# Weights and sum of the two experts' results moved into the experts' loop, by adding scatters, with a copy to the output behind it

## What was changed

Each row in the sorted table now carries, behind its 192 columns, the number of its output row and eight chances: the probabilities of its two picks at their experts' places, zero elsewhere. ScalarE's second copy of the normalised rows goes away, since both picks now send the same row. In the experts' loop VectorE forms each row's weight from the chances and the importance (`weigh`), and ScalarE multiplies the summed result by it (`scale`). GpSimd's scatter adds into the residual rows in DRAM; each scatter waits until the one before it has landed. `combine` is gone; when the last scatter has landed, two DMAs copy the whole sum, 5184 rows of 768 bytes, to the output. The residual rows are stored in output order already in `attention`.

```diff
+GOAL = DIM
+CHANCES = DIM + 1
+ROW = CHANCES + EXPERTS
...
-                sp.dma_start(h2_dram[bass.ds(i, 1), 0:2 * PTILE, :].rearrange("a (t p) d -> p (a t) d", t=2),
-                             h_back[0:PTILE, p, 0:2, :]).then_inc(h2_out[p], 16)
-                sp.dma_start(h2_dram[bass.ds(i, 1), 2 * PTILE:N, :].rearrange("a p d -> (a p) d"), h_back[:, p, 2, :]).then_inc(h2_out[p], 16)
+                patches = sum_dram[bass.ds(i, 1), 0:2 * PTILE, :].rearrange("a (g w) d -> w (a g) d", w=GRID)
+                for t in range(2):
+                    sp.dma_start(patches[t * TILE_COLS:(t + 1) * TILE_COLS, :, :], h_back[0:PTILE, p, t, :]).then_inc(h2_out[p], 16)
+                sp.dma_start(sum_dram[bass.ds(i, 1), 2 * PTILE:N, :].rearrange("a p d -> (a p) d"), h_back[:, p, 2, :]).then_inc(h2_out[p], 16)
...
-                sum_last(probs_now[:, :, :], of_pick[:, :, :, :].rearrange("p t k e -> p (t k) e"))
-                pool.nop(nofuse=True)
-                step(pool.tensor_copy(pick_probs[:, bass.ds(i, 1), :, :].rearrange("p i t k -> p (i t k)"), probs_now[:, :, 0]), wait=False)
-                step(pool.tensor_copy(picks[:, bass.ds(i, 1), :, :, :].rearrange("p i t k e -> p (i t) k e"), pick[:, :, :, :]), wait=False)
+                step(pool.tensor_tensor(routed[:, p, :, CHANCES:ROW], of_pick[:, :, 0, :], of_pick[:, :, 1, :], ALU.add))
...
-            def post_second(i, p):
-                act.wait_ge(x2_ready, 3 * (i + 1))
-                act.activation(routed[:, p, 1, :, 0:DIM], routed[:, p, 0, :, 0:DIM], ACT.Copy).then_inc(x2_copied, 1)
...
+        COPIES = 2
+        flat_sum = sum_dram[0:TOKENS, :].rearrange("(a n) d -> a (n d)", a=2 * EXPERTS * COPIES)
+        flat_out = out.rearrange("i n d -> (i n) d").rearrange("(a n) d -> a (n d)", a=2 * EXPERTS * COPIES)
+
+        def copy_out(q, c):
+
+            q.wait_ge(all_stored, 1)
+            part = slice(c * 2 * EXPERTS, (c + 1) * 2 * EXPERTS)
+            q.dma_start(flat_out[part, :], flat_sum[part, :]).then_inc(copied_out, 16)
 
...
+            copy_out(sp, 0)
+            sp.wait_ge(copied_out, 16 * COPIES)
...
-                pool.wait_ge(y_ready, j + 1)
+                pool.wait_ge(result_ready, j + 1)
+                if u:
+                    pool.wait_ge(stored[u - 1], of_slot(j, u, 16) + 16)
+                elif not isinstance(j, int) or j > 0:
+                    pool.wait_ge(stored[AHEAD - 1], of_slot(j, u, 16))
                 pool.nop(nofuse=True)
-                pool.indirect_dma_start(results_dram[:, :], bass.IndirectOffsetOnAxis(goal_int[:, u, :], 0),
-                                        result[:, u, :], None, bounds_check=RESULTS - 1,
-                                        oob_is_err=False).then_inc(stored[u], 16)
-
-            with pool.Fori(0, BLOCKS // AHEAD) as it:
+                pool.indirect_dma_start(sum_dram[:, :], bass.IndirectOffsetOnAxis(goal_int[:, u, :], 0),
+                                        result[:, u, :], None, compute_op=ALU.add).then_inc(stored[u], 16)
+
+            for u in range(AHEAD):
+                store(u, u)
+            with pool.Fori(1, BLOCKS // AHEAD) as it:
                 for u in range(AHEAD):
                     store(it * AHEAD + u, u)
             for u in range(AHEAD):
                 pool.wait_ge(stored[u], 16 * (BLOCKS // AHEAD))
+            pool.nop(nofuse=True).then_inc(all_stored, 1)
...
+            def scale(j, u):
+
+                act.wait_ge(y_ready, j + 1)
+                act.wait_ge(weight_ready, j + 1)
+                if not isinstance(j, int) or j >= AHEAD:
+                    act.wait_ge(stored[u], of_slot(j, u, 16))
+                act.activation(result[:, u, :], summed[:, u % 2, :], ACT.Copy, scale=weight[:, u % 2:u % 2 + 1]).then_inc(result_ready, 1)
...
                 x_half(j + 1, u + 1)
+                scale(j - 1, (u - 1) % AHEAD)
...
+            copy_out(act, 1)
...
             def finish(j, u):
                 dve.wait_ge(y_mm, j + 1)
 
-                dve.tensor_reduce(result[:, u, :], ps_y[:, u % 2, 0:2 * DIM].rearrange("p (k d) -> p d k", k=2), AX, ALU.add).then_inc(y_ready, 1)
+                if not isinstance(j, int) or j >= 2:
+                    dve.wait_ge(result_ready, j - 1)
+                dve.tensor_reduce(summed[:, u % 2, :], ps_y[:, u % 2, 0:2 * DIM].rearrange("p (k d) -> p d k", k=2), AX, ALU.add).then_inc(y_ready, 1)
+
+            def balance():
+
+                dve.wait_ge(ones_ready, 2)
+                dve.tensor_copy(expert_no[:, :], expert_int[:, :]).then_inc(balance_step, 1)
+                dve.wait_ge(balance_step, 2)
+                dve.tensor_scalar(inverse[:, :], inverse[:, :], 1.0, 0.01, ALU.add, ALU.add).then_inc(balance_step, 1)
+                dve.wait_ge(balance_step, 3)
+                dve.reciprocal(inverse[:, :], inverse[:, :]).then_inc(balance_step, 1)
+                dve.tensor_tensor(past[:, :, :], table[:, 0, :].rearrange("p (j e) -> p j e", e=1).to_broadcast([128, BLOCKS, EXPERTS]),
+                                  expert_no[:, :].rearrange("p (j e) -> p j e", j=1).to_broadcast([128, BLOCKS, EXPERTS]),
+                                  ALU.is_equal).then_inc(balance_step, 1)
+                dve.wait_ge(balance_step, 5)
+                dve.tensor_tensor(past[:, :, :], past[:, :, :],
+                                  inverse[:, :].rearrange("p (j e) -> p j e", j=1).to_broadcast([128, BLOCKS, EXPERTS]),
+                                  ALU.mult).then_inc(balance_step, 1)
+                dve.wait_ge(balance_step, 6)
+
+            def weigh(j, u):
+
+                dve.tensor_copy(of_now[:, :], past[:, bass.ds(j, 1), :].rearrange("p j e -> p (j e)")).then_inc(now_ready, 1)
+                dve.wait_ge(rows_in[u], of_slot(j, u, 16) + 16)
+                dve.tensor_tensor_reduce(chance[:, 0, :], rows[:, u, CHANCES:ROW], inverse[:, :], 1.0, 0.0,
+                                         ALU.mult, ALU.add, ratio[:, 0:1]).then_inc(ratio_ready, 1)
+                dve.wait_ge(now_ready, j + 1)
+                dve.nop(nofuse=True)
+                dve.tensor_tensor_reduce(chance[:, 1, :], rows[:, u, CHANCES:ROW], of_now[:, :], 1.0, 0.0,
+                                         ALU.mult, ALU.add, ratio[:, 1:2]).then_inc(ratio_ready, 1)
+                dve.wait_ge(ratio_ready, 2 * (j + 1))
+                dve.nop(nofuse=True)
+                dve.reciprocal(ratio[:, 0:1], ratio[:, 0:1]).then_inc(inverted, 1)
+                if used(j):
+                    dve.wait_ge(result_ready, j - 1)
+                dve.wait_ge(inverted, j + 1)
+                dve.nop(nofuse=True)
+                dve.tensor_tensor(weight[:, u % 2:u % 2 + 1], ratio[:, 1:2], ratio[:, 0:1], ALU.mult).then_inc(weight_ready, 1)
 
             def first():
                 goal(0, 0)
                 x_half(0, 0)
                 goal(1, 1)
                 x_half(1, 1)
+                balance()
 
             def middle(j, u):
                 h_half(j - 1, u - 1)
                 goal(j + 1, (u + 1) % AHEAD)
                 x_half(j + 1, u + 1)
+                weigh(j - 1, (u - 1) % AHEAD)
                 finish(j - 1, (u - 1) % AHEAD)
 
             def last(j, u):
                 h_half(j - 1, u - 1)
+                weigh(j - 1, u - 1)
                 finish(j - 1, u - 1)
                 h_half(j, u)
+                weigh(j, u)
                 finish(j, u)
 
             pipeline(dve, first, middle, last)
...
+            for t, rows_t in enumerate(TILE_ROWS):
+                mm = pe.matmul(ps_y[:, 1, 0:EXPERTS], ones[0:rows_t, :], importance[0:rows_t, t, :], start=(t == 0), stop=(t == 2))
+            mm.then_inc(imp_mm, 1)
...
-def combine(nc, h2_dram, results_dram, picks, pick_probs, importance, out):
...
         w1_raw = sb("w1_raw", [128, EXPERTS * INNER, DIM])
         w1_in = ctx.enter_context(nc.semaphore("w1_in"))
         tokenize(nc, x, gamma, beta, W, b, h_dram)
         attention(nc, txt, basis_w, core, head_residual, value_w, value_b, router_w, h_dram,
-                  h2_dram.rearrange("(i n) d -> i n d", i=IMAGES), rows_dram, (picks, pick_probs, places, importance), w1, w1_raw, w1_in)
-        experts(nc, w1, w2, rows_dram, results_dram, places, w1_raw, w1_in)
-        combine(nc, h2_dram, results_dram, picks, pick_probs, importance, out)
+                  sum_dram[0:TOKENS, :].rearrange("(i n) d -> i n d", i=IMAGES), rows_dram, (places, importance), w1, w1_raw, w1_in)
+        experts(nc, w1, w2, rows_dram, sum_dram, places, importance, w1_raw, w1_in, out)
 
```

More of the change, by code:

```diff
@@ L521 @@
 LN_SCALE, TURN_AT, LATENTS_AT, VALUES_AT = 2, 5, 6, 6
-POST_SECOND = 9
 PICKS_AT = 3
@@ L536, with attention @@
           for a in (0, BANK) for c in range(3) if max(a, c * N) < min(a + BANK, (c + 1) * N)]
-def attention(nc, txt, basis_w, core, head_residual, value_w, value_b, router_w, h_dram, h2_dram, rows_dram, kept,
```

(200 more changed lines are left out.)

14 lines of the change are left out of this document (2 added, 12 removed).

## What the kernel has to compute

```python
logits = flat @ router_w.T
probs = softmax(logits)
topk_probs, topk_idx = top_k(probs, 2)
importance = probs.sum(axis=0)                       # over all 5184 rows
running = 1 + 0.1 * (importance - 1) + 0.01
balanced = topk_probs / running[topk_idx]
balanced = balanced / balanced.sum(axis=-1, keepdims=True)
outs = silu(flat @ w1[e].T) @ w2[e].T                # e: the two picked of 8 experts, 512 hidden
h = h + (outs * balanced).sum(over the two experts)
```

## The kernel as it stood

| what | us |
|---|---|
| median of three runs | 1392.78 (1391.24 to 1395.32) |
| the profiled execution's own span | 1388.5 |
| TensorE matmul busy | 1108.4 (80%) |
| VectorE busy | 843.9 (61%) |
| ScalarE busy | 600.5 (43%) |
| GpSimd busy | 367.4 (26%) |
| experts' loop, first to last scatter of results | 1000.8 to 1307.1 |
| stage `combine`, first load to the end | 1317.6 to 1388.5 |

### Profiler output for the unedited kernel

The page is one execution under the profiler, slowest core; times in us unless marked ns, Lnnn a source line. Parts: engine busy times, 40 slices in busy tenths (PEclk is TensorE's granted clock), DMA queues, the critical chain, the costliest instruction groups (busy, mean ns, idle before and its releaser), DMA issues. The chain is left out here.

```text
span 1388.5 us, 26527 instructions
## 1 busy us (share of the span) xinstructions
PE 1108.4 (80%) x7836; PEld 892.1 (64%) x7837; DVE 843.9 (61%) x2213; ACT 600.5 (43%) x1065; POOL 367.4 (26%) x705
## 2 busy tenths in 40 slices
PE   1669866798998999999999999851999999999500
PEld 1668864566776676677767667631788888888400
DVE  3579975756767767777776776132644444444365
ACT  0158852354555555454555555321544444444200
POOL 2112220000123333232333323255022222222232
PEclk9869986999999999999999999555799999999855
DMA  8440014000011111001110000013321111111087
GB/s 191 98 126 20 20 35 140 2 2 23 14 32 38 38 30 31 27 22 36 36 36 29 29 22 24 30 33 94 99 58 53 55 57 57 54 55 43 14 230 228
DMA packets 78852, 78.39 MB, mean 56 GB/s; under 512 B 11279, under 2 KB 69652, under 8 KB 78800
## 3 DMA queue, kind: packets, MB, share of 16 engines
q1 hardware_dynamic: 59564, 50.80, 13.5%
q0 software_dynamic: 11008, 20.76, 4.9%
q10 hardware_dynamic: 8228, 6.17, 1.8%
HBM read 49.53 MB, written 28.51 MB: 56 GB/s over the span
## 5 line engine op out<-in xcount | busy, mean ns | idle before, releaser
L1138 DVE TENSOR_REDUCE row_max<-ps_s 108x3 f32<-108x972 f32 x186 | 217.7, 1170 | 91.8 <-PE ps_s L1399 89.8
L977 ACT ACTIVATE probs<-ps_t 108x972 f32<-108x972 f32 x192 | 188.4, 981 | 184.8 <-PE ps_t L1422 184.1
L1421 PE MATMUL ps_t<-q_lo,lat_one 65*108 65x324 f32 (+2 forms) x768 | 207.5, 305 | 24.5 <-ACT probs L977 16.4
L1422 PE MATMUL ps_t<-q_hi,lat 128*108 128x324 f32 (+2 forms) x768 | 196.2, 296 | 0.0
L1421 PEld LDWEIGHTS ps_t<-q_lo,lat_one 65*108 65x108 f32 x768 | 139.6, 182 | 51.9 <-ACT probs L977 35.3
L887 POOL TENSOR_TENSOR h_back<-h_back,scaled 98x128 f32<-98x128 f32 x96 | 35.5, 389 | 460.5 <-DVE scaled L1156 381.5
L1726 POOL DMA_INDIRECT results<-result,goal_int x88 | 86.5, 983 | 248.4 <-DVE result L1867 221.5
L1133 DVE TENSOR_TENSOR q_lo<-ps_q,q_hi 64x324 fp32r<-64x324 f32 x192 | 92.5, 482 | 86.9 <-ACT q_hi L970 84.4
L1399 PEld LDWEIGHTS ps_s<-lat,q_hi 128*108 128x108 f32 x744 | 98.8, 174 | 67.4 <-issue 52.6
L1422 PEld LDWEIGHTS ps_t<-q_hi,lat 128*108 128x108 f32 x768 | 140.5, 183 | 0.0
L1399 PE MATMUL ps_s<-lat,q_hi 128*108 128x324 f32 x744 | 133.3, 302 | 8.8 <-ACT q_hi L970 7.4
(11 more groups left out here) (261 smaller groups left out, 2406.3 us busy)
## 6 DMA issues: line engine op xcount, KB each, us to landing
lines<-in_x SPq DMA_DIRECT2D x8, 1176.0 KB
rows<-rows_by_expert SPq DMA_DIRECT2D x88, 96.5 KB, 1.9
part<-results SPq DMA_DIRECT2D x32, 147.0 KB
w_raw<-in_L_ffn_w SPq DMA_DIRECT2D x1, 3072.0 KB, 14.2
w_raw<-in_L_ffn_w SPq DMA_DIRECT2D x2, 1536.0 KB, 13.1
part<-results SPq DMA_DIRECT2D x16, 192.0 KB
h<-tok SPq DMA_DIRECT2D x28, 84.0 KB
h_front<-h SPq DMA_DIRECT2D x16, 147.0 KB
```

Source lines behind the costliest of these rows:

```text
L977: act.activation(probs[:, slot, :], ps_t[0:KEYS, 0:3 * N], ACT.Exp, scale=SCORE_SCALE).then_inc(probs_ready, 1)
L1138: dve.tensor_reduce(row_max[:, p, :, h], src[0:KEYS, 0:3 * N].rearrange("p (c m) -> p c m", c=3), AX, ALU.max).then_inc(max_ready, 1)
L1421: pe.matmul(ps_t[0:KEYS, a:b], lat_one[:, p, keys], q_lo[:, p, h, queries], start=True, stop=False)
L1422: mm = pe.matmul(ps_t[0:KEYS, a:b], lat[:, p, keys], q_hi[:, p, h, queries], start=False, stop=True)
```

## A guess before measuring

The prediction took the experts' loop to bound the kernel at 4.45 us a block, set by the longer of engines' chain and scatter chain. 1393 minus 57 at the end plus 92 in the loop gave 1428 us, range 1382 to 1490.

## Measured

Slower: a run takes 1.3% more time than it did.

| | before | after |
|---|---|---|
| median, us | 1392.0 | 1409.6 |
| profiled execution's span, us | 1388.5 | 1407.4 |
| first scatter of a result, us | 1000.8 | 1004.9 |
| last scatter of a result, us | 1307.1 | 1389.1 |
| from there to the end, us | 81.4 | 18.3 |

The ratio is 1.0131, with a 95% interval of 1.0103 to 1.016: the kernel is 1.3% slower. The last three lines of the table split the 18.9 us between the two spans: 4.1 us ahead of the loop's first scatter, 77.9 us more between the first and the last scatter (384.1 against 306.2), and 63.1 us less behind it.

A forecast was written before the change was run, and what follows sets the result against it.

The forecast's parts named there:

- engines' chain: Experts' loop: scaling and `weigh` hold back the next high half feeding TensorE, so the block grows from 3.41 to 4.2-4.5 us.
- scatter chain: Experts' loop: serial scatters, 0.83 us to start, 0.98 us work, 2.3 us landing; 4.1 us if landing counts from issue's end.
- case for the other side: Experts' loop: scatter chain 3.1 us, `weigh` hidden, block 3.9 us, adding 43 us; kernel 1379 us; chance of faster 0.20.
- The end of the kernel: Behind the last scatter: 80 us replaced by 23 us of landing, start and 3.98 MB copy, saving 57 us.
- The loop's price: Experts' loop: 4.45 us a block from whichever chain is longer, 1.04 us more over 88 blocks, adding 92 us.
- scaling ahead of the high half: Experts' loop: ScalarE scales a result before taking the next high half, holding that half back by 0.5 us.
- the weight's term: Experts' loop: `weigh`, five dependent VectorE operations estimated at 1.2 us, holds the high half back by up to 0.9 us more.
- The copies that attention lost: Attention: the two copies of rows that go away are off TensorE's path, worth about nothing.

## Looking back

### Why the prediction was right, and where its terms were off

**The main cause.** The kernel is slower because each of the 88 scatters now adds in DRAM and waits for the one before it: 3.6 us from issue to landing and about 0.8 us to the next start, 4.4 us a block where a block took 3.5 us. In the changed kernel's own trace the results lie ready up to some 20 us before their scatters start. With plain scatters in the same series, which leaves the sum out, the kernel took 1374.5 us instead of 1409.6, and with adding scatters that went to two tables by turns, so that each waited only for the one before the last, 1377.7 us; there the second table's part is left out of the output. Both are faster than the kernel before, at 1391 us.

**How far it was luck.** The direction and the block's 4.4 us were forecast, but neither of the two chains behind that figure was priced right: the overpriced engines' chain happened to reach 4.5 us, close to where the underpriced scatter chain really ran. The prediction's case for the other side had the engines at 3.9 us and the landing counted from the start of the issue, and both held; it gave 1379 us, close to the 1374.5 us that the kernel takes with plain scatters. What turned that gain into a loss is the price of adding, 1.3 us a scatter, which lifted the scatter chain from below the engines' chain to above it, and for which the prediction had no number.

**The end of the kernel.** The prediction took 57 us off, with 2.3 us for the last landing, about 2 us of start and 17.5 us for a copy of 3.98 MB at the last stage's 227 GB/s. (These come to 21.8 us; it wrote 23.) Measured were 63 us: the last scatter took 3.7 us until the copies were issued, and start and copy together 14.6 us instead of 19.5, at 284 GB/s while it ran. The mechanism was right and the rate low by a fifth.

**The loop's price.** The prediction took 4.45 us a block, from whichever of two chains was longer, without saying which. The measured average is 4.42 us, so the level was right. It then set this against the steady 3.41 us, where the average of all blocks before was 3.52 us, and so charged 92 us where 78 us were paid. That is most of the 18 us by which 1428 us was too high.

**The scatter chain, built from parts that missed in opposite ways.** It was put at 4.1 us if landing counts from the end of the issue, and adding could only lengthen it. The landing counts from the start of the issue, which the prediction had given to the other side as 3.1 us; adding then brought 1.3 us, 0.6 of them in GpSimd's issue, and 3.1 became 4.4. The prediction had no row with an adding scatter, and gave adding no size.

**The engines' chain.** The prediction put it at 4.2 to 4.5 us, from 3.41 us, 0.5 us for the scaling ahead of the high half and up to 0.9 us for the weight; with the whole 0.9 us that would be 4.8, and why only a part was taken it does not say. The 0.5 us held and the weight's term did not. The chain runs at 3.93 us in the block read here and at 4.05 us on average over the first 49: the weight's five operations took about 1.0 us but ran while TensorE was in its second layer, and only the scaling ahead of the high half counted. It was shown at 4.03 and 4.07 us as the average block once the scatters no longer set the pace, with plain scatters and with two tables. With two tables and the scaling moved behind the high half, the block fell to 3.58 us and the kernel to 1334.2 us. So the forecast that ScalarE's order would cost was right as a mechanism, but in the measured kernel it costs nothing: moved alone, with the serial scatters kept, it left the kernel at 1415.0 us.

**Off the path.** The copies that attention lost showed no gain, as forecast; the experts' loop even starts 4.1 us later. The four edited kernels, with the same attention, started it between 1001.9 and 1007.9 us, so this is not assigned to a part of the change.

**Against the rule for one DMA.** The Trainium skill, in DMA: Bandwidth & Descriptors, section Anatomy of one DMA — SWDGE (gpsimd) path, gives a DMA from GpSimd a fixed cost of about 2.0 us and its bytes at 436 GB/s. By that page a block's 98 KB would land in an estimated 2.2 us; the plain scatter's 2.3 us agrees, and the adding scatter's 3.6 us does not. On the same page, section Two DMAs through the same engine are not ordered, the Trainium skill says that only the completion semaphore orders dependent DMAs, which is what the wait is for; no run here let two adding scatters into one table overlap.

### What to carry to other kernels

A chain of dependent DMAs cost here, for each link, the time from issue to landing plus 0.75 us until GpSimd started the next; count that against the period of the loop it stands in before putting it there. A term that can only lengthen a chain needs a size: adding was worth 1.3 us here and decided the outcome. Where two chains compete for a period, price both: mending the shorter one alone gives nothing here, and is worth 43 us once the longer is broken. And where a profile names a releaser, compare its end with the start it is said to release: here a named one had ended some 20 us too early to be it. The dependence was spread over two targets instead of being waited out; joining them afterwards has a price, which was not timed here.

### What the runs showed of the hardware

Adding costs in three places. GpSimd spends 1.55 us on the issue of 128 rows of 768 bytes, against 0.96 us plain. The landing, from the start of the issue, goes from 2.3 to 3.6 us, so some 0.7 us of it lie behind the issue. And the DMA engines are busier for the same bytes. The software queue's rows of the DMA view, 1100 to 1300 us, show it; first of the changed kernel:

```profile
q0 software_dynamic: 6560, 4.49, 22.1%
```

Then of the kernel with plain scatters, and otherwise the same:

```profile
q0 software_dynamic: 2374, 4.90, 7.1%
```

These are packets, MB and share of 16 engines' time. With 45 and 50 scatters in the window, that is 146 against 47 packets a scatter, and 22.1% of 3200 us over 45, 15.7 us of engine time, against 4.5 us. Spread over 16 engines this is 1.0 against 0.3 us, and the difference is about the 0.7 us that the landing grew behind the issue; that the one makes the other was not tested.

The copy from DRAM to DRAM reached 284 GB/s, more than the 227 GB/s at which the old stage moved its loads and stores through SBUF.
